# Making the split halves of the expert weights during attention, parked in DRAM, and routing the last block later between expert tiles

## The edit

The eight W2 and the W1 of experts 4 to 7 (in eight parts of 128 rows) are loaded, split into halves and stored to DRAM at chosen steps of attention, in SBUF room that attention does not use yet; GpSimd issues the loads of both halves in the last block and behind it. Two slots of the ring of score tiles are lent for this until unit 107. VectorE makes the low half of a unit before the subtraction of another instead of after it. GpSimd converts no weights any more. The last block's masks, scale, ranks, slots and scatter, and the second table of tiles, are put later and interleaved with the adds of the tiles. The diff, cut to its core:

```diff
@@ constants
-W2_ORDER = tuple(range(E))
+PARK2_STEP = (23, 30, 37, 40, 43, 46, 53, 62)
+PARK2_PLACE = (1, 0, 1, 0, 1, 0, 1, 1)
+PARK1_STEP = (75, 79, 83, 87, 91, 95, 99, 103)
+PARK_FROM, PARK_SLOTS, PARK_END = E // 2, (19, 20), 107
...
-            n = BASE_SLOTS + (LATE_SLOTS if u >= LATE_FROM else 0)
+            n = BASE_SLOTS + (LATE_SLOTS if u >= PARK_END else LATE_SLOTS - 2 if u >= LATE_FROM else 0)
...
+FETCH2_STEP = [PV_STEP[first(NP2 - 1) + 2 * e + 2] for e in range(E - 1)]
-W2_STEP = [PV_STEP[first(NP2 - 1) + min(2 * e + 3, NP2 - 1)] + 4 for e in range(E)]
-EARLY_W2, POOL_W2 = 4, 5
-CHOOSE_TURN, STATS_TURN, RANK_TURN, NORM_TURN, SLOTS_TURN, SCATTER_TURN = 3, 4, 5, 6, 6, 5
-TAB_TURN, TAB_PS_TURN, TAB_COPY_TURN = 8, 10, 11
+CHOOSE_TURN, MASK_TURN, STATS_TURN, SCALE_TURN, RANK_TURN, NORM_TURN, SLOTS_TURN, SCATTER_TURN = 3, 2, 4, 4, 6, 7, 8, 9
+TAB_TURN, TAB_PS_TURN, TAB_COPY_TURN = 9, 14, 15
@@ SyncE
-            def load_w2(e):
...
+            def load_half(e):
+
+                sp.wait_ge(xt_ps, EARLY_X)
+                k = PARK2_PLACE[e]
+                if PARK2_PLACE[:e].count(k):
+                    sp.wait_ge(parked2[k], 32 * PARK2_PLACE[:e].count(k))
+                sp.dma_start(half_lo[:, PARK2_PLACE[e], :, 0:D].bitcast(F32),
+                             w2[e].rearrange("(c p) n -> p c n", p=P)).then_inc(half_loaded[k], 16)
+
+            def park_half(e):
+                sp.wait_ge(half_done, e + 1)
+                sp.dma_start(w2_parts[0][e].bitcast(F32).rearrange("p (c n) -> p c n", n=D), half_hi[:, PARK2_PLACE[e], :, 0:D].bitcast(F32)).then_inc(parked2[PARK2_PLACE[e]], 16)
+                sp.dma_start(w2_parts[1][e].bitcast(F32).rearrange("p (c n) -> p c n", n=D), half_lo[:, PARK2_PLACE[e], :, 0:D].bitcast(F32)).then_inc(parked2[PARK2_PLACE[e]], 16)
...
+                for e in at_step(PARK2_STEP, s - 1):
+                    park_half(e)
+                for e in at_step(PARK2_STEP, s + 2):
+                    load_half(e)
+                for n in at_step(PARK1_STEP, s - 1):
+                    park_part(n)
+                for n in at_step(PARK1_STEP, s + 2):
+                    load_part(n)
-                for e in at_step(W1_STEP, s):
+                for e in at_step(W1_STEP[:PARK_FROM], s):
                     load_w1(e)
@@ TensorE
-            pe.wait_ge(w1_done, E)
+            pe.wait_ge(w1_done, PARK_FROM)
+            for e in range(PARK_FROM, E):
+                pe.wait_ge(w1_loaded[e], 32)
...
-                        pe.wait_ge(w2_done, E)
+                        for e in range(E):
+                            pe.wait_ge(w2_loaded[e], 32)
@@ ScalarE
+            def half_high(e):
+                k = PARK2_PLACE[e]
+                act.wait_ge(half_loaded[k], 16 * (PARK2_PLACE[:e].count(k) + 1))
+                copy(half_hi[:, PARK2_PLACE[e], :, 0:D], half_lo[:, PARK2_PLACE[e], :, 0:D].bitcast(F32)).then_inc(half_hi_done, 1)
+
+            def part_high(n):
+                act.wait_ge(part_loaded, 16 * (n + 1))
+                copy(part_hi, part_in).then_inc(part_hi_done, 1)
...
+                for e in at_step(PARK2_STEP, s):
+                    half_high(e)
+                for n in at_step(PARK1_STEP, s):
+                    part_high(n)
@@ VectorE
+                u = unit_ahead(s, LOW_AHEAD)
+                if u is not None:
+                    p_low(u)
                 u = unit_ahead(s, SUB_AHEAD)
                 if u is not None:
                     shift(u)
-                u = unit_ahead(s, LOW_AHEAD)
-                if u is not None:
-                    p_low(u)
...
-                if isinstance(t, int) and t < E - POOL_W2:
-                    w2_low(POOL_W2 + t)
@@ GpSimd
+            def fetch_w1(e):
+
+                pool.wait_ge(scores_ps, first(NP2 - 1) + min(2 * e + 3, NP2))
+                pool.wait_ge(parked1, 32 * DC * (E - PARK_FROM))
+                for part, parked in zip((w1_hi, w1_lo), w1_parts):
+                    pool.dma_start(part[:, :, e], parked[e].rearrange("c p n -> p c n")).then_inc(w1_loaded[e], 16)
+
+            def fetch_w2(e):
+
+                pool.wait_ge(pv_done, first(NP2 - 1) + min(2 * e + 3, NP2))
+                for k in range(2):
+                    pool.wait_ge(parked2[k], 32 * PARK2_PLACE.count(k))
+                for part, parked in zip((w2_hi, w2_lo), w2_parts):
+                    pool.dma_start(part[:, e, 0:HC * D], parked[e]).then_inc(w2_loaded[e], 16)
...
-            for e in range(POOL_W2):
-                w2_low(e)
-            masks(NP2 - 1)
-            x1_scale(NP2 - 1)
...
-            for u in range(FU):
-                if u == SCATTER_TURN:
+            for t in range(2 * FU):
+                if t == MASK_TURN:
+                    masks(NP2 - 1)
+                if t == SCALE_TURN:
+                    x1_scale(NP2 - 1)
+                if t == SCATTER_TURN:
                     prepare_rows(NP2 - 1)
                     scatter(NP2 - 1)
-                add_rows(u, u)
-            with pool.Fori(1, RA) as r:
+                add_rows(t, t % FU)
+            with pool.Fori(2, RA) as r:
```

More of the change, by code:

```diff
@@ L81, in ring_slots @@
         if k is None:
-            n = BASE_SLOTS + (LATE_SLOTS if u >= LATE_FROM else 0)
+            n = BASE_SLOTS + (LATE_SLOTS if u >= PARK_END else LATE_SLOTS - 2 if u >= LATE_FROM else 0)
             k = max((k for k in range(11 if u > first(NP2 - 1) else 0, n) if next_use.get(k, STEPS) > PV_STEP[u]),
-                    key=lambda k: next_use.get(k, STEPS))
+                    key=lambda k: (k in PARK_SLOTS, next_use.get(k, STEPS)))
         after = next_use.get(k)
@@ L106 @@
 B2_STEP = PV_STEP[first(NP2 - 1) + 5] + 1
-W2_STEP = [PV_STEP[first(NP2 - 1) + min(2 * e + 3, NP2 - 1)] + 4 for e in range(E)]
 ROWS_STEP = STEPS - 4
-EARLY_W2, POOL_W2 = 4, 5
-CHOOSE_TURN, STATS_TURN, RANK_TURN, NORM_TURN, SLOTS_TURN, SCATTER_TURN = 3, 4, 5, 6, 6, 5
-TAB_TURN, TAB_PS_TURN, TAB_COPY_TURN = 8, 10, 11
+CHOOSE_TURN, MASK_TURN, STATS_TURN, SCALE_TURN, RANK_TURN, NORM_TURN, SLOTS_TURN, SCATTER_TURN = 3, 2, 4, 4, 6, 7, 8, 9
+TAB_TURN, TAB_PS_TURN, TAB_COPY_TURN = 9, 14, 15
 def moe_block(nc, x, wq, wk, wv, wo, wg, w1, b1, w2, b2, out):
     xg = nc.dram_tensor("xg_rows", (ZERO_TILE + SPARE * P, ROW), F32, kind="Internal").ap()
+    w1_parts = [nc.dram_tensor(f"w1_{n}_parts", (E, DC, P, H), F32R, kind="Internal").ap() for n in ("hi", "lo")]
+    w2_parts = [nc.dram_tensor(f"w2_{n}_parts", (E, P, HC * D), F32R, kind="Internal").ap() for n in ("hi", "lo")]
     x_tiles = x[0].rearrange("(n p) d -> p n d", p=P)
@@ L191, in moe_block @@
             x_early = sb("x_early", [P, NT // 2, VW], F32, under)
+        with ExitStack() as under:
+            sb("v_hi_skip", [P, 24, VW], F32R, under)
+            half_lo = sb("half_lo", [P, 2, HC, VW], F32R, under)
+            sb("v_lo_skip", [P, 24, VL], F32R, under)
+            half_hi = sb("half_hi", [P, 2, HC, VL], F32R, under)
         v_hi = A("v_hi", [P, NT, VW], F32R)
@@ L204, in moe_block @@
         max_all = A("max_all", [P, 2 * P])
+        part_lo, part_hi = (ring_lo[:, k] for k in PARK_SLOTS)
+        part_in = ring[:, PARK_SLOTS[0]]
         x_late = ring[:, BASE_SLOTS:BASE_SLOTS + 2].rearrange("p k (a d) -> p k a d", d=D)
@@ L274, in moe_block @@
         pads_ready, padded = sem("pads_ready"), sem("padded")
+        half_hi_done, half_done = map(sem, ("half_hi_done", "half_done"))
+        half_loaded, parked2 = ([sem(f"{n}{k}") for k in range(2)] for n in ("half_loaded", "parked2"))
+        part_loaded, part_hi_done, part_done, parked1 = map(sem, ("part_loaded", "part_hi_done", "part_done", "parked1"))
         w1_loaded = [sem(f"w1_loaded{e}") for e in range(E)]
         w2_loaded = [sem(f"w2_loaded{e}") for e in range(E)]
-        fb_loaded, w1_hi_done, w2_hi_done, w1_done, w2_done = map(
-            sem, ("fb_loaded", "w1_hi_done", "w2_hi_done", "w1_done", "w2_done"))
+        fb_loaded, w1_hi_done, w1_done = map(sem, ("fb_loaded", "w1_hi_done", "w1_done"))
         xf_loaded = [sem(f"xf_loaded{i}") for i in range(FU)]
@@ L368, in load_w1, with load_part, park_part @@
                              ).then_inc(w1_loaded[e], 16)
-            def load_w2(e):
-                sp.wait_ge(pv_done, first(NP2 - 1) + min(2 * e + 3, NP2))
-                sp.dma_start(w2_lo[:, e, 0:HC * D].bitcast(F32).rearrange("p (c n) -> p c n", n=D),
-                             w2[e].rearrange("(c p) n -> p c n", p=P)).then_inc(w2_loaded[e], 16)
+            def load_half(e):
[9 more added lines that the diff above has]
+                sp.dma_start(w2_parts[1][e].bitcast(F32).rearrange("p (c n) -> p c n", n=D), half_lo[:, PARK2_PLACE[e], :, 0:D].bitcast(F32)).then_inc(parked2[PARK2_PLACE[e]], 16)
+            def load_part(n):
+                e, c = PARK_FROM + n // DC, n % DC
+                sp.wait_ge(v_done, NP2)
+                if n > 0:
+                    sp.wait_ge(parked1, 32 * n)
```

(75 more changed lines are left out.)

## The program it belongs to

```python
x = L0_attn_in_features                       # (1, 4096, 256)
h = layernorm(x)
Q, K, V = h @ Wq.T, h @ Wk.T, h @ Wv.T
attn = softmax(where(causal, Q @ K.T / 16, -inf))
x = x + (attn @ V) @ Wo.T
h = layernorm(x)
probs = softmax(h @ Wg); top 2 of 8 experts, weights divided by their sum
y = relu(h @ W1[e] + b1[e]) @ W2[e] + b2[e]   # W1[e] 256x512, W2[e] 512x256
x = x + sum over the two experts of weight * y
```

## Baseline

| | before |
|---|---|
| time, median of 3 runs | 811.13 us (810.78 to 811.7) |
| the profiled execution's own time | 811.36 us |
| its span | 809.6 us |
| TensorE matmul busy | 738.6 us (91%) |
| VectorE busy | 565.7 us (70%) |
| ScalarE busy | 416.0 us (51%) |
| GpSimd busy | 311.4 us (38%) |
| mean granted TensorE clock | 0.978 |
| HBM read, written | 30.43 MB, 24.15 MB |
| chain that ended last, by engine | PE 72%, DVE 15%, issue 4%, ACT 4%, POOL 2%, DMA 2% |

### One profiled run, no edit

The page is one execution under the profiler, slowest core; times in us unless marked ns, Lnnn a source line. Parts: engine busy times, 40 slices in busy tenths (PEclk is TensorE's granted clock), DMA queues, the critical chain, the costliest instruction groups (busy, mean ns, idle before and its releaser), DMA issues.

```text
span 809.6 us, 18256 instructions
## 1 busy us (share of the span) xinstructions
PE 738.6 (91%) x5534; PEld 701.0 (87%) x5535; DVE 565.7 (70%) x1424; ACT 416.0 (51%) x837; POOL 311.4 (38%) x453
## 2 busy tenths in 40 slices
PE   6888898998999999999999996868799999999995
PEld 5888898998999999999999896758698999899994
DVE  3587787776768686867686987776566666666663
ACT  3456565655556565656565775644234333433342
POOL 6125565444235150504050402533544444444434
PEclk9999999999999999999999998899999999999998
DMA  6101121121111010100010434621455444444443
GB/s 210 39 27 54 53 87 53 47 67 40 40 40 34 22 52 17 39 28 27 4 51 1 142 105 172 228 98 20 101 100 106 72 72 78 80 73 72 77 74 39
DMA packets 46122, 55.53 MB, mean 69 GB/s; under 512 B 4832, under 2 KB 41440, under 8 KB 45792
## 3 DMA queue, kind: packets, MB, share of 16 engines
q1 hardware_dynamic: 31664, 35.17, 14.2%
q0 software_dynamic: 13568, 18.90, 12.8%
q10 hardware_dynamic: 816, 0.53, 0.2%
HBM read 30.43 MB, written 24.15 MB: 67 GB/s over the span
## 4 chain that ended last, share of the span: by engine, by line
PE 72%; DVE 15%; issue 4%; ACT 4%; POOL 2%; DMA 2%; DVEq 1%; POOLq 0%; ACTq 0%; SPq 0%
PE ps L468 43%; PE ps L566 7%; PE ps L570 7%; PE ps L568 7%; PE ps L690 4%; DVE ring_lo L931 3%; PE ps L534 2%; DVE x L1018 2%; DVE stat L1029 1%; DVE pair_max L975 1%; DVE ring L1001 1%; POOL xg_rows L1426 1%; DMA wg_sb<-in_L_ffn_Wg 1%; DVE w_lo L931 1%; ACT x_early L752 1%
## 5 line engine op out<-in xcount | busy, mean ns | idle before, releaser
L566 PE MATMUL ps<-v_hi,p_hi 128*128 128x266 f32 x528 | 159.8, 303 | 25.6 <-DVE ring_lo L931 24.8
L1458 POOL DMA_INDIRECT out<-y_sb,xf x71 | 110.3, 1554 | 128.9 <-ACT y_sb L899 65.1
L468 PE MATMUL ps<-q_hi,xt_hi 128*128 128x256 f32 (+1 forms) x544 | 154.8, 285 | 0.1
L570 PE MATMUL ps<-v_hi,ring_lo 128*128 128x266 f32 x528 | 153.5, 291 | 0.0
L468 PE MATMUL ps<-q_lo,xt_hi 128*128 128x256 f32 (+1 forms) x544 | 153.4, 282 | 0.0
L468 PE MATMUL ps<-q_hi,xt_lo 128*128 128x256 f32 (+1 forms) x544 | 153.2, 282 | 0.0
L568 PE MATMUL ps<-v_lo,p_hi 128*128 128x264 f32 x528 | 152.9, 290 | 0.0
L566 PEld LDWEIGHTS ps<-v_hi,p_hi 128*128 128x128 f32 x528 | 102.3, 194 | 32.1 <-issue 17.8
L774 ACT COPY ring<-ps 128x512 f32<-128x512 f32 (+1 forms) x136 | 78.0, 573 | 67.9 <-PE ps L468 67.9
L931 DVE TENSOR_TENSOR ring_lo<-ring,p_hi 128x512 fp32r<-128x512 f32 (+1 forms) x136 | 97.6, 717 | 19.9 <-ACT p_hi L790 19.9
L468 PEld LDWEIGHTS ps<-q_hi,xt_hi 128*128 128x128 f32 x544 | 103.4, 190 | 0.3 <-ACT ring L774 0.3
(11 more groups left out here) (212 smaller groups left out, 1701.0 us busy)
## 6 DMA issues: line engine op xcount, KB each, us to landing
xf<-xg_rows SPq DMA_DIRECT2D x71, 130.0 KB, 2.4
w_lo<-in_L_ffn_W SPq DMA_DIRECT2D x16, 512.0 KB, 3.9
x_res<-in_L_attn_in_features SPq DMA_DIRECT2D x16, 256.0 KB, 2.9
out<-x SPq DMA_DIRECT2D x16, 256.0 KB, 2.2
ring<-in_L_attn_in_features SPq DMA_DIRECT2D x8, 256.0 KB, 2.7
b_sb<-in_L_ffn_b SPq DMA_DIRECT2D x1, 2048.0 KB, 8.6
x_early<-in_L_attn_in_features SPq DMA_DIRECT2D x6, 256.0 KB, 6.4
out<-y_sb,xf POOLq DMA_INDIRECT x71, 3.8
```

The lines of the kernel that those rows point to most:

```text
L468: ins = nc.tensor.matmul(dst, a, b, start=start and k == 0, stop=stop and k == n - 1, skip_group_check=not check)
L566: nc.tensor.matmul(ps_o[:, j], hi, v_hi[:, kt], start=i == 0 and n == 0, stop=False, skip_group_check=True)
L570: ins = nc.tensor.matmul(ps_o[:, j], lo, v_hi[:, kt], start=False, stop=end, skip_group_check=True)
L1458: G.indirect_dma_start(out=out, out_offset=bass.IndirectOffsetOnAxis(ap=xf[:, u, C_TOK:C_TOK + 1].bitcast(U32), axis=0), in_=y_sb[:, u], i ...
```

## On the chip

Change in run time: -0.58%.

The changed kernel took 805.79 us (median of 7 runs, 804.17 to 808.32) against 811.13 us: ratio 0.9942, 95% interval 0.9922 to 0.9962. It is 5 us faster, where 25 were forecast.

A forecast was written before the change was run, and what follows sets the result against it. TensorE was taken to set the pace over most of attention, with time lost at the handover to the experts. 811 - 30 + 3 + 3 = 787, stated as 786 us, range 777 to 798.

The forecast's parts named there:

- The direction: Whole kernel: the change makes it faster, chance 0.95; same 0.02, slower 0.03.
- two costs that it put at 3 us each: Conversions moved into attention, 3 us; last fetched W2 landing late for the second expert tile, 3 us.
- Making W2's halves during attention: In attention: about 15 us of conversions on VectorE mostly hidden, but TensorE already idles 14 of 210 us; charged 3 us.
- The wait for the fetched W2: In the tail: some 350 GB/s asked for, last W2 a few us late for the second expert tile; 3 us.
- The gain: Handover, 480 to 600 us: shorter vector work, interleaved routing and steady clock return 85% of 35 us, 30 us.
- the rival of the prediction: Tail and attention: TensorE sits 25 us for W2, clock lowered, conversions cost another 7; 814 us, slower 0.03.

## Review

### Why the prediction was wrong

The change made the kernel 5.3 us faster (811.1 to 805.8, ratio 0.9942 +- 0.0020) where 25 us were forecast. The direction and the large gain where attention hands over to the experts were right; two costs that it put at 3 us each were far larger.

**The main cause.** Making W2's halves during attention takes back about half of what the change gains. With W2's loads, halvings and stores left out of attention, and the same volume loaded at the end, the kernel took 792.1 us, ratio 0.9773: the work costs 13.7 us (+- 3), and the prediction charged 3. It reasoned from shares: VectorE 74% and ScalarE 60% busy from 90 to 300 us, so that 15 us of VectorE's work, 8 x 1.22 of it for W2, would mostly hide. This step failed. ScalarE's 1.04 us for each high half had no place in the sum at all.

In that stretch TensorE waits for the chain through VectorE and ScalarE at changes of block, and each conversion stands in their order of work ahead of results that TensorE needs. In the traces the first low half of a block came 4.9 us after the maximum before it with a conversion between, 3.0 us without, and TensorE waited 3.87 us for it instead of 1.96.

Over 90 to 300 us TensorE was busy 188.9 us with W2's loads and halvings (and no stores) and 197.3 without any of them, at a mean granted clock of 0.96 against 0.98, and ran 1491 matmuls against 1593. By the counts 102 / 8.1 = 12.6 us are lost; 8.4 us of it are idle time, and about 0.02 x 210 = 4 us, an estimate from rounded clocks, lie in the clock. Such counts vary by some 20 from run to run (505 to 528 up to 90 us, where all changed kernels do the same), but the two groups lie far apart: the six kernels that halve W2 in attention ran 1484 to 1516 matmuls from 90 to 300 us with TensorE idle 19 to 22 us, the two that do not 1589 and 1593 with 13 and 14 us.

It is the work and not the transfers. With only W2's stores left out the kernel took 804.6 us (0.993), and ScalarE waited for no transfer in that stretch. With the load issued ahead of the store, and the last conversion put earlier, away from the room it shares with later work, it took 804.6 us (0.992): ScalarE's 4.7 us wait on a store was gone, and what came back, 1.9 us (+- 2.8), is not told from none.

W1's parts in the later blocks are another matter. From 300 to 400 us the kernel after ran 820 matmuls, before 810, with the conversions of W1 in there: TensorE sets the pace and the lag of VectorE is taken up. Part of the 820 is VectorE's new order. With the old order, and W1's parts in place, the kernel ran 967 matmuls from 300 to 420 us, where the kernel before, without them, ran 964. No run took W1's parts away alone, so that they are nearly free is read from these counts and not shown by a time.

**The wait for the fetched W2.** The prediction charged 3 us for W2's halves landing late. With only the high halves fetched (4 MB instead of 8) the kernel took 799.4 us, ratio 0.985: 7.5 us (+- 3.2) faster. In the trace after GpSimd issues W2's loads from 516.6 to 533.4 us; the DMA engines moved 406 and 401 GB/s from 520 to 540 us, and the last load took 11.4 us to land. TensorE ran 74 matmuls from 530 to 550 us where the steady rate is 137.

The prediction spread the volume over all of the last block's products, 25 to 30 us. But a load can go only when its room is free and GpSimd has come to it. The last five of the eight W2 waited for TensorE to free their room, the last until 532.4 us, and it then took 11.4 us to land behind the others. The first three waited for GpSimd, which issued the scatter of the block before the last from 510.9 to 516.6 us. By the ends of TensorE's products in the timeline their room was free at about 510.5, 513.7 and 517.0 us, and they were issued at 516.6, 517.8 and 518.8. At 404 GB/s, the mean from 520 to 540 us, about 2 MB could have gone ahead in those 6 us; that is 5 us, an estimate, against the 4.2 us that TensorE waited. It was not tried.

The Trainium skill, page "DMA: Bandwidth & Descriptors", section "Where 436 GB/s comes from", says that for loads from HBM the HBM side binds at about 358 GB/s per core. The section ahead of it, "Measured (HBM→SBUF, 128 partitions, SWDGE, issued from GpSimd)", gives that figure for each of two cores that stream at once, and a measured 425 GB/s, for 16 MB, with one core alone. This kernel runs on one core, and its 406 and 401 GB/s over 10 us each lie near the latter.

**The gain.** It was put at 30 us, 85% of the 35 that the stretch from 480 to 600 us lost. If the effects add up, which no run tested, the measured ones give 5.3 + 13.7 + 7.5 = 26.5 us (+- 4), so this term was nearly right, for mixed reasons. The counts say about the same: with only the high halves fetched TensorE ran 803 matmuls from 480 to 600 us, where the kernel before ran 620, and 183 more are 23 to 27 us at 8.1 or 6.84 per us (an estimate). 4.4 us (+- 2.8) of it are the later routing: with the old one put back the kernel took 810.0 us (0.9996), and the rows of tile 8 came late again (97 matmuls from 560 to 580 us, where the kernel after ran 146). 2.7 us (+- 2.2) are VectorE's new order, low half ahead of subtraction: with the old order 809.8 us (0.9975). The prediction's sum had no term for that. The remaining 19 us, by subtraction and not by a run, are the conversions taken out of the tail, among them GpSimd's, beside which VectorE's subtraction took 2.46 and 2.85 us instead of 0.69. The time lies above the range (777 to 798 us) because both costs missed on the same side, by 10.7 and 4.5 us. Even the rival of the prediction, which reached 814 us, put the conversions in attention at 7 us, or 10 if these come on top of the 3.

### What to carry to other kernels

Work moved to an earlier stage is free where the engine that sets the pace never waits there for the engine that takes the work; a busy share of 74% says nothing of it when the waits on that engine's results are already in the profile. Look in the target stretch for waits on results of the engine, and put the moved work into a stretch without such waits: here a conversion with 1.04 us of ScalarE and 1.23 us of VectorE cost about 1.7 us in the early blocks (13.7 / 8), and the half-size parts in the later blocks left the matmul rate as high as before. To put the work behind the awaited results in the engine's order would be the other way; it was not tried here. When a stage gets shorter, go through its loads one by one: each starts at the later of two moments, when its room is free and when its issuing engine comes to it. What starts last has all the others ahead of it.

### What the runs showed of the hardware

The clock is lost beside the waits, not only in them. From 500 to 510 us of the kernel after, behind a wait of 3.1 us at the change of block, the granted clock was 0.68, and with 3.2 us idle only 35 matmuls ran, where the steady rate gives 81:

```profile
500.00:510.00 10.00, 6.78 (x35) 6.48 (x36) 7.79 (x28) 4.43 (x10) 4.47 (x12) 0.68 0.89 325
```

From 505 to 510 us TensorE was never idle and still ran only 26 matmuls, at a granted clock of 0.50, which is 1.2 instead of 2.4 GHz: the products started 0.22 us apart, and 0.12 us apart when the clock was back at full, from 510.6 us on. Unexpected was also the height of the DMA rate, 406 GB/s over 10 us of loads issued by GpSimd in 4 KB rows, while TensorE kept 75 matmuls in those 10 us, as in the 10 before.
